# End stage of an attention-and-experts kernel: part of the sums and residual adds done on GpSimd instead of VectorE

## What was changed

GpSimd makes the sums of chunks 3 and 4 (`POOL_SUMS`), and VectorE waits for those sums ahead of the statistics. Of ScalarE's chunks, 1 and 2 (`POOL_ADDS`) are multiplied by VectorE as before but added to `xr` by GpSimd; chunk 0 stays with VectorE. The outputs are sent in the order 3, 4, 1, 0, 2 instead of 3, 4, 1, 2, 0. (`t_` in GpSimd's block is its tensor_tensor.)

```diff
+        POOL_SUMS, POOL_ADDS = (3, 4), (1, 2)
+
         def to_output(dve, s, normed_, count):
...
                                     .to_broadcast([P, (hi - lo) // TPB, TPB, C]), op=ALU.mult).then_inc(scaled, 1)
+            if s in POOL_ADDS:
+                return
             dve.wait_ge(scaled, count)
             nc.vector.tensor_tensor(hn[:, lo:hi, :], hn[:, lo:hi, :], xr[:, lo:hi, :], op=ALU.add
                                     ).then_inc(out_made, 1)
...
-            for count, s in enumerate(NORM_DVE + NORM_ACT):
+            for made in ((out_made, 1), (out_made, 2), (pool_out, 1), (out_made, 3), (pool_out, 2)):
+                s = POOL_ADDS[made[1] - 1] if made[0] is pool_out else (NORM_DVE + NORM_ACT[2:])[made[1] - 1]
                 lo, hi = CHUNKS[s]
-                sp.wait_ge(out_made, count + 1)
+                sp.wait_ge(*made)
                 sp.dma_start(out_tiles[:, lo:hi, :], hn[:, lo:hi, :]).then_inc(st_out, 16)
...
+            for s in POOL_SUMS:
+                lo, hi = CHUNKS[s]
+                pool.wait_ge(ld_y[s], 16)
+                t_(hn[:, lo:hi, :], y_got[:, lo:hi, 0, :], y_got[:, lo:hi, 1, :], op=ALU.add).then_inc(pool_sum, 1)
+            for count, s in enumerate(POOL_ADDS):
+                lo, hi = CHUNKS[s]
+                pool.wait_ge(scaled, count + 1)
+                t_(hn[:, lo:hi, :], hn[:, lo:hi, :], xr[:, lo:hi, :], op=ALU.add).then_inc(pool_out, 1)
...
             for s, (lo, hi) in enumerate(CHUNKS):
-                dve.wait_ge(ld_y[s], 16)
-                v.tensor_tensor(hn[:, lo:hi, :], y_got[:, lo:hi, 0, :], y_got[:, lo:hi, 1, :], op=ALU.add
-                                ).then_inc(fin_sum, 1)
+                if s not in POOL_SUMS:
+                    dve.wait_ge(ld_y[s], 16)
+                    v.tensor_tensor(hn[:, lo:hi, :], y_got[:, lo:hi, 0, :], y_got[:, lo:hi, 1, :], op=ALU.add
+                                    ).then_inc(fin_sum, 1)
                 if s >= 1:
                     merged(s - 1)
-                dve.wait_ge(fin_sum, s + 1)
+                if s in POOL_SUMS:
+                    dve.wait_ge(pool_sum, POOL_SUMS.index(s) + 1)
+                else:
+                    dve.wait_ge(fin_sum, s + 1)
                 for t in range(lo, hi):
                     last = v.bn_stats(stats[:, t, :], hn[:, t, :])
```

More of the change, by code:

```diff
@@ L266, in adaln_attention_moe_kernel @@
         ld_y = [sem(f"ld_y{s}") for s in range(len(CHUNKS))]
+        pool_sum, pool_out = sem("pool_sum"), sem("pool_out")
         ggb_made, xg_made, fin_sum, fin_stat, fin_main = (
```

## The program it belongs to

```python
h = _layernorm(x) * (1 + ca) + sa
x = x + ga * attention(h)
h = _layernorm(x) * (1 + cb) + sb          # goes to the experts
out = h + sum of the gated outputs of the token's experts
x = x + gb * (_layernorm(out) * gamma + beta)
```

## Baseline

| | |
|---|---|
| median of 3 runs | 425.87 us (425.8 to 426.48) |
| profiled execution: its time / its span | 427.88 us / 426.1 us |
| last scatter of expert rows landed | 404.15 us of the span |
| chunks' rows landed, chain of waits: chunk 2, which the sum of it waited for | 410.96 us |
| ScalarE's ten normalisations | from 418.30 us, 3.96 us |
| issues of the five outputs | 419.3 to 423.8 us |
| an output from issue to landing | 256 KB: 2.3 us; 128 KB: 2.1 us (median) |

### One profiled run, no edit

One profiled execution on the slowest core, in us unless ns is written; L12 is line 12 of the kernel. 1 busy time (PEld: TensorE's weight loads), 2 busy tenths in 40 slices (PEclk: granted clock), 3 DMA queues, 4 the chain that ended last, 5 costly groups with the idle time before them and its releaser, 6 DMA issues.

```text
span 426.1 us, 8082 instructions
## 1 busy us (share of the span) xinstructions
PE 373.9 (88%) x2551; PEld 320.6 (75%) x2551; DVE 332.0 (78%) x1302; ACT 288.2 (68%) x861; POOL 199.4 (47%) x219
## 2 busy tenths in 40 slices
PE   8978999999999999999999999998956987999200
PEld 2767799999999999999899899988855544888100
DVE  4868988899899999999989989986767662243167
ACT  3567889888888888898898798886514232664203
POOL 4052544953672574465465454365230017776600
PEclk9989999999999999999999999999959989999855
DMA  9898000000000000000000000000099205450053
GB/s 177 228 365 183 1 2 0 3 1 2 1 2 2 1 2 1 2 2 1 2 1 2 0 2 2 0 2 1 2 233 336 27 2 50 50 27 29 3 197 99
DMA packets 35274, 21.74 MB, mean 51 GB/s; under 512 B 16632, under 2 KB 32392, under 8 KB 35104
## 3 DMA queue, kind: packets, MB, share of 16 engines
q1 hardware_dynamic: 31680, 18.19, 16.1%
q0 software_dynamic: 1280, 1.67, 4.1%
q10 hardware_dynamic: 2272, 1.38, 1.1%
HBM read 16.64 MB, written 5.57 MB: 52 GB/s over the span
## 4 chain that ended last, share of the span: by engine, by line
PE 68%; DVE 11%; ACT 8%; DMA 7%; issue 3%; POOL 2%; POOLq 0%; SPq 0%; ACTq 0%; DVEq 0%
PE banks L887 16%; PE banks L889 16%; PE banks L888 16%; PE banks L928 8%; PE banks L1143 4%; ACT S L681 4%; DMA wqk<-in_L_attn_Wq_dram 2%; ACT pT L694 2%; PE banks L1071 2%; DMA y_got<-ye_dram 1%; DMA xe_sb<-h_dram,token_of 1%; DMA mod<-mod_dram 1%; DVE kT L1334 1%; PE banks L828 1%; PE banks L1058 1%
## 5 line engine op out<-in xcount | busy, mean ns | idle before, releaser
L566 POOL TENSOR_TENSOR S<-S,rowinv 128x512 f32<-128x512 f32 x64 | 94.0, 1469 | 123.6 <-DVE rowinv L1356 123.6
L681 ACT ACTIVATE S<-S,rowmin 128x128 f32<-128x128 f32 (+1 forms) x256 | 113.6, 447 | 34.1 <-DVE rowmin L1329 34.1
L1329 DVE CUSTOM_DVE_ANT_0 S<-banks,bias_sb 128x128 f32<-128x128 f32 (+1 forms) x256 | 76.0, 353 | 10.8 <-PE banks L889 10.8
L1334 DVE TENSOR_TENSOR pT<-banks,pT 128x512 fp32r<-128x512 f32 x96 | 65.6, 684 | 5.9 <-ACT pT L694 5.6
L928 PE MATMUL banks<-ident,S 128*128 128x128 f32 x384 | 57.7, 272 | 3.1 <-DVE pT L1334 3.1
L694 ACT ACTIVATE pT<-banks 128x512 fp32r<-128x512 f32 x96 | 56.2, 586 | 1.4 <-PE banks L928 1.4
L681 ACT ACTIVATION_READ_ACCUMULATOR S<-S,rowmin 128x1 f32 x256 | 49.0, 191 | 0.0
L928 PEld LDWEIGHTS banks<-ident,S 128*128 128x128 f32 x384 | 44.1, 140 | 4.2 <-DVE pT L1334 3.8
L1334 DVE TENSOR_TENSOR u_r<-banks,u_r 128x512 fp32r<-128x512 f32 x64 | 43.5, 679 | 2.7 <-ACT u_r L706 2.6
L1334 DVE TENSOR_TENSOR kT<-banks,kT 128x512 fp32r<-128x512 f32 x64 | 42.8, 685 | 2.8 <-ACT kT L724 1.7
L887 PE MATMUL banks<-pT,h_r 128*128 128x512 f32 (+1 forms) x128 | 43.4, 339 | 0.3 <-DVE pT L1334 0.3
(11 more groups left out here) (283 smaller groups left out, 887.6 us busy)
## 6 DMA issues: line engine op xcount, KB each, us to landing
mod<-mod_dram SPq DMA_DIRECT2D x1, 2304.0 KB, 11.6
bias_sb<-band_dram SPq DMA_DIRECT2D x4, 512.0 KB, 7.5
y_got<-in_L_ffn_W_dram SPq DMA_DIRECT2D x1, 2048.0 KB, 13.3
ye_dram<-zeros SPq DMA_DIRECT2D x1, 1024.0 KB, 14.6
h_dram<-hn SPq DMA_DIRECT2D x1, 1024.0 KB, 6.9
ye_dram<-hn SPq DMA_DIRECT2D x1, 1024.0 KB, 9.0
y_got<-ye_dram ACTq DMA_DIRECT2D x2, 512.0 KB, 6.1
xr<-in_L_attn_x_dram SPq DMA_DIRECT2D x1, 768.0 KB, 8.2
```

The lines of the kernel that those rows point to most:

```text
L566: t_(part, part, rowinv[:, r, HG * k:HG * k + HG].unsqueeze(2) .to_broadcast([P, HG, hi - lo]), op=ALU.mult).then_inc(normed, 1)
L681: nc.scalar.activation(part, part, ACT.Exp, scale=-1.0, bias=rowmin[:, r, k:k + 1], accum_out=rowsum[:, r, k:k + 1]).then_inc(expd, 1)
L1329: v.tensor_tensor_reduce(out=dst, in0=src, in1=row, scale=-1.0, scalar=3e38, op0=ALU.add, op1=ALU.min, accum_out=rowmin[:, r, col:col + 1] ...
L1334: return v.tensor_tensor(dst, src, high.bitcast(f32), op=ALU.subtract)
```

## A guess before measuring

The prediction took VectorE's chain after the last load of expert rows as the bound. Sums at net 0 to +0.1 us and the end at about zero gave 425.9 us, range 425.3 to 426.7 us.

## On the chip

Change in run time: +0.39%.

The changed kernel took 428.07 us (median of 20 runs, 426.25 to 431.01) against 426.48 us of the kernel before (median of 20 runs, 424.15 to 427.87). The ratio is 1.0039, with a 95% interval of 1.0025 to 1.0054: slower by about 1.6 us. The profiled execution after took 428.35 us, its span 426.6 us.

What follows compares the result with a forecast made beforehand.

Steps and rivals of the forecast that it cites:

- GpSimd's pace: GpSimd's two-operand work on 128x512, in sums and adds: estimated at 1.29 us, about twice VectorE's time.
- The sums bring nothing: Sums of chunks 3 and 4 moved to GpSimd: the 0.9 us are lost in VectorE's wait, net 0 to +0.1 us.
- VectorE's statistics and merging of chunk 3: After GpSimd's chunk 3 sum: 0.76 us of statistics and 0.29 us of merging, then chunk 4's statistics at 415.0 us.
- The end: Closing adds: GpSimd's add after chunk 2's product runs 422.25 to 423.55 us, last issue about 0.2 us earlier; net about zero.
- The larger last output: Last output sent, now 256 KB: 2.3 us to landing against 2.1.
- The strongest way to a slower time: GpSimd at 1.9 us per 128x512 beside VectorE: 0.6 us on sums, 0.6 us on last add, 427.1 us; slower, chance 0.12.

## Looking back

### Why the prediction was wrong

The prediction expected no change, and the kernel became slower by 1.6 us. The main cause: GpSimd's add of chunk 2 comes late in the kernel, and two paths to the end hang on it, each of which by itself ends 1.4 to 1.5 us later than the kernel before did. It holds VectorE's add of chunk 0 (1.37 us instead of 0.42), and so the outputs behind it; and GpSimd's closing drain (the instruction with which each engine ends its program) ends 3.4 us after it, while an output needs 1.9 to 2.4 us from its issue to its landing. With chunk 2's add alone back on VectorE, the time from ScalarE's first normalisation to the end fell from 9.32 to 8.19 us (7.80 before the change). With both adds back it was 7.81 us.

Point by point, what the prediction said:

- *GpSimd's pace: 1.29 us for 128x512.* Right. Its adds and sums took 1.26 to 1.38 us.
- *The sums bring nothing, since chunk 3's rows land only when VectorE would take them anyway; net 0 to +0.1 us.* The mechanism was right, since GpSimd's sum waited for chunk 3's rows as forecast; the size was too small. From the start of chunk 3's sum to ScalarE's first normalisation it takes 5.90 us with the sums on GpSimd and 5.66 us with them on VectorE, so +0.24 us. VectorE's statistics of chunk 3 start 1.30 us after that sum starts instead of 0.88, a loss of 0.42 us, and only 0.17 us come back up to chunk 4's statistics (1.20 us from one start to the next instead of 1.37), not the 0.33 us that chunk 4's sum took. The term that was mis-sized is VectorE's statistics and merging of chunk 3: the prediction had 0.76 + 0.29 = 1.05 us for them, and with the sum of chunk 4 gone they took those 1.20 us. As the trace reads, that sum had filled the time in which VectorE has to wait for its own statistics before it can merge them; that was not tried by itself.
- *The end: "GpSimd's add then runs from 422.25 to 423.55 us", so the last issue comes about 0.2 us earlier.* This is the step that failed, in two ways. First, it let two engines run side by side at the pace that each has alone. VectorE's product of chunk 2 and its add of chunk 0 were held while GpSimd's adds ran, the product for 0.35 us and the add for 0.95 us, and the last output was issued 6.45 us after ScalarE's first normalisation instead of 5.46, 1.0 us later where the prediction had 0.2 us earlier. When VectorE's second operand came from PSUM, the add took 0.42 us beside GpSimd's, so it is VectorE's two operands from SBUF that count. Second, it took the landing of the last output for the end of the kernel. GpSimd's drain is an end of its own: a memset of 0.20 us put on GpSimd after all other work, in the kernel before, lengthened the time after the first normalisation from 7.80 to 9.24 us with no engine held.
- *The larger last output: 2.3 us to landing against 2.1, +0.2 us.* Right in direction, half in size: the last output took 2.4 us instead of 2.0, +0.4 us. Chunk 0's output was still on its way then, which may be a part of it; that was not tried. When chunk 2 was sent before chunk 0 instead, SyncE (which waits until all outputs have landed) was through 0.4 us sooner and the kernel no sooner, because of the drain.
- *The strongest way to a slower time: GpSimd at 1.9 us per 128x512 beside VectorE.* The direction was right and the engine wrong. GpSimd kept its pace; VectorE, which started second, was slowed.

The held operations could have been forecast from the kernel before. There, VectorE's subtraction of two 128x256 SBUF tiles took 0.53 to 0.84 us in the six cases in which GpSimd was at work on SBUF tiles as it started, and ended 0.28 us after GpSimd's operation each time; in the two cases in which GpSimd was idle it took 0.41 and 0.42 us. The add of chunk 0 ended 0.28 us after GpSimd's too.

The Trainium skill bears on this hold: its page "SBUF — State Buffer", under "Who interferes with whom", says that a VectorE instruction with two SBUF inputs contends with a GpSimd instruction that reads SBUF, and under "Summary: rules for kernel authors" that the one that issues second blocks until the first is done. The traces agree on the hold: 1.37 us for VectorE's add behind GpSimd's, 0.42 us with one input in PSUM.

No one path explains the whole: SyncE's end and that of GpSimd's drain came within 0.1 us of each other in the changed kernel, so taking away either alone does not bring back the time from the first normalisation to the end: it is 8.83 us with VectorE's second operand in PSUM, so that nothing is held, and 9.35 us with chunk 2 sent before chunk 0, so that SyncE is through sooner. How much of the median's 1.6 us belongs to each cannot be split further than this. These attributions rest on the trace of one execution of each kernel, since the whole times, with intervals of about 0.25% to either side, cannot tell most of the kernels apart. Traces that should agree do: the end takes 7.80 us before and 7.81 us with both adds back, 9.32 us with the whole change and 9.27 us with the adds alone. Chunk 3's sum to the first normalisation takes 5.90 to 5.91 us in the five kernels with the sums on GpSimd and 5.65 to 5.66 us in the three with them on VectorE.

### What to carry to other kernels

Before work is moved to an idle engine, look at what runs on the others in the same microsecond, not only at its own pace: where VectorE took two operands from SBUF beside GpSimd's work on SBUF, a 128x256 operation ended only 0.28 us after GpSimd did. Look also for the same pairing in the trace that is there already: here it was on record before the change. Near the end of a kernel an idle engine is not free: its last instruction has a closing drain behind it, and for GpSimd that ended 3.4 us later, longer than an output took to land. Where two paths end together, an experiment that removes one of them moves the time little, so read both ends in the trace before a cause is dropped.

### What the runs showed of the hardware that was not expected

- GpSimd's closing drain ended 3.4 us (3.34 to 3.36 by the unrounded times of the eight traces) after its last instruction, whatever that was: a scatter, a sum, an add or a memset of 0.20 us. VectorE's drain in the changed kernel ended with its last add (421.9 + 1.41 = 423.3, and 423.29). The chain of waits does not show it, as it ends with the last instruction of the program's own; the drain stands with the instructions of the helper's line.
- The drain could have been read before the change: it ended at 406.4 us there, 3.4 us after GpSimd's last scatter instruction.
- The holding may go both ways. GpSimd's add of chunk 2 took 1.38 us where VectorE's product of chunk 0 was still running as it started, and 1.27 us where that product had an operand in PSUM. What made the difference of 0.11 us was not tried by itself.
